# A mixture-of-depths stage as a wave of four parts in two PSUM banks each

**Trace summary.** The page is one execution under the profiler, slowest core; times in us unless marked ns, Lnnn a source line. Parts: engine busy times, 40 slices in busy tenths (PEclk is TensorE's granted clock), DMA queues, the critical chain, the costliest instruction groups (busy, mean ns, idle before and its releaser), DMA issues. The chain is left out here.

```text
span 2141.8 us, 52378 instructions
## 1 busy us (share of the span) xinstructions
PE 1937.1 (90%) x17543; PEld 1368.4 (64%) x17543; DVE 1406.0 (66%) x3153; ACT 1132.4 (53%) x2463; POOL 804.9 (38%) x800
## 2 busy tenths in 40 slices
PE   7999889999889999999989999989999999984764
PEld 6999756666544444444437764468888888883543
DVE  4777679999735455455438954457777777774575
ACT  4777578888733333333326633345656665652233
POOL 1111178888623333333334410024444444441020
PEclk9999879999979999999999989999999999995776
DMA  4522211211123121211110017742232222211002
GB/s 173 151 39 39 35 50 52 57 53 51 40 89 116 79 80 40 79 79 44 74 40 0 0 79 303 306 143 77 84 86 84 77 84 86 86 50 51 1 16 64
DMA packets 132798, 167.92 MB, mean 78 GB/s; under 512 B 7545, under 2 KB 121465, under 8 KB 122873
## 3 DMA queue, kind: packets, MB, share of 16 engines
q1 hardware_dynamic: 132004, 166.52, 24.0%
q10 hardware_dynamic: 720, 0.46, 0.1%
HBM read 117.90 MB, written 48.79 MB: 78 GB/s over the span
## 5 line engine op out<-in xcount | busy, mean ns | idle before, releaser
L1518 POOL TENSOR_TENSOR e_pn<-e_p,e_rc 128x1232 f32<-128x1232 f32 x64 | 219.5, 3429 | 179.1 <-DVE e_rc L1751 179.1
L882 POOL TENSOR_TENSOR c_gu<-c_tb,c_sg 128x512 f32<-128x512 f32 x128 | 161.8, 1264 | 332.3 <-PE c_ps_y L927 164.9
L1016 ACT ACTIVATE c_sg<-c_ps_a 128x512 f32<-128x512 f32 x160 | 95.5, 597 | 239.5 <-PE c_ps_b L912 239.4
L1603 PE MATMUL e_ps<-e_vo,EW 128*128 128x128 f32 x1280 | 175.2, 277 | 2.9 <-ACT EW L1671 2.9
L1572 PE MATMUL e_ps<-cT,e_g 128*128 (+1 forms) x1024 | 166.8, 296 | 5.2 <-ACT EW L1658 5.2
L911 PE MATMUL c_ps_a<-c_h,w_c_w 128*128 128x512 f32 x320 | 167.3, 604 | 0.0
L1671 ACT ACTIVATE EW<-e_ps 128x512 f32<-128x512 f32 (+1 forms) x192 | 99.9, 522 | 123.7 <-PE e_ps L1592 123.7
L912 PE MATMUL c_ps_b<-c_h,w_c_w 128*128 128x512 f32 x320 | 164.3, 595 | 0.0
L927 PE MATMUL c_ps_y<-c_gu,w_c_w 128*128 128x512 f32 x320 | 163.3, 592 | 0.5 <-POOL c_gu L882 0.5
L1603 PEld LDWEIGHTS e_ps<-e_vo,EW 128*128 128x128 f32 x1280 | 160.3, 193 | 3.8 <-issue 3.8
L1559 PE MATMUL e_ps<-EW,e_xT 128*128 128x308 f32 x512 | 147.8, 429 | 12.4 <-ACT EW L1658 12.4
(11 more groups left out here) (383 smaller groups left out, 4525.0 us busy)
## 6 DMA issues: line engine op xcount, KB each, us to landing
e_vo<-vo_dram SPq DMA_DIRECT2D x64, 640.0 KB, 4.6
vo_dram<-e_vb SPq DMA_DIRECT2D x38, 1024.0 KB, 3.9
c_cb<-cb_dram SPq DMA_DIRECT2D x32, 1024.0 KB, 5.6
b_vb<-ctxb_dram SPq DMA_DIRECT2D x64, 208.0 KB, 2.4
XT<-xT_dram SPq DMA_DIRECT2D x1, 3584.0 KB, 12.3
a_xa<-x_dram SPq DMA_DIRECT2D x1, 3584.0 KB, 21.8
sums_dram<-a_xa SPq DMA_DIRECT2D x14, 256.0 KB, 3.6
X<-sums_dram SPq DMA_DIRECT2D x7, 512.0 KB
```

Of the source, the lines that this page charges most:

```text
L882: nc.gpsimd.tensor_tensor(gu[:, i % GR, :], tb[:, i % 2, :], sg[:, q, :], ALU.mult).then_inc(gp_sb, 1)
L1518: nc.gpsimd.tensor_tensor(pn[:, s % 2, 0:SC, :], p[:, s % 2].rearrange("p h k -> p k h"), rc[:, s % 2].unsqueeze(1).to_broadcast([S, SC, H ...
L1603: last = nc.tensor.matmul(ps_y[:, 0:D], pT[:, s % 2, j, :], vo[:, s, j, :], start=j == 0, stop=j == PC - 1)
```

**Old kernel.**

| what | value |
|---|---|
| time, median of 3 runs | 2140.18 us (2138.52 to 2142.51) |
| time of the profiled execution | 2143.59 us |
| its span | 2141.8 us |
| PE busy | 1937.1 us (90%) |
| DVE busy | 1406.0 us (66%) |
| ACT busy | 1132.4 us (53%) |
| POOL busy | 804.9 us (38%) |

**Computes.**

```python
weights = (x @ router_w)[..., 0] + router_b[0]
topv, topi = jax.lax.top_k(weights, 16)
sel_mask = (weights > topv[:, -1][:, None]).astype(x.dtype)
sel_idx = jnp.sort(topi[:, :15], axis=1)
x_sel, w_sel, m_sel = ...                    # the rows, their weights, their mask
hn = rmsnorm(x_sel, ln1)
q, kk, v = rope(heads(hn @ wq)), rope(heads(hn @ wk)), heads(hn @ wv)
a = softmax(q @ kk.T / sqrt(8) + m_sel)
x1 = x_sel + (a @ v).reshape(b, 15, 128) @ wo
x2 = x1 + gelu(rmsnorm(x1, ln2) @ w1) @ w2
out = zeros.at[bidx, sel_idx].set(x2 * w_sel[..., None]) + x * (1.0 - sel_mask)[..., None]
x = layernorm(x + out)
```

**Modification.** Only `phase_f` and one constant change. The two pairs become a wave of 15 stages and 18 steps: in step t every part p with 0 <= t - p < 15 does its stage t - p, in the order of the parts, on each engine. Every part has tiles of its own and two PSUM banks. The queries' spread goes into `GM`, whose gather is over by then. Scores are made in tiles of 32 x 32 of the array, so that the keys are spread over 4 heads instead of 16, all by VectorE. The weighting of the rows before the scatter makes 2 copies instead of 8, and the scatter contracts over 32 partitions instead of 128. The seven large constants are loaded after the round trip's DMAs have been issued. ScalarE takes over the two scalings of the transposed rows and the scale and floor under the root.

```diff
@@ phase_f
-        ps = f.ps("ps", [128, 2, 4, 512])
-        pairs = [(0, 1), (2, 3)]
+        ps = f.ps("ps", [128, PARTS, 2, 512])
+        def at_stage(t):
+            return [(p, t - p) for p in range(PARTS) if 0 <= t - p < STAGES]     # STAGES = 15
@@ sync
-            for dst, src in items:
-                sp.dma_start(dst, src).then_inc(landed, 16)
+            for dst, src in soon:
+                sp.dma_start(dst, src).then_inc(soon_in, 16)
             sp.wait_ge(pk_sb, 1)
             sp.dma_start(scratch[:], pack[:]).then_inc(pk_out, 16)
             sp.wait_ge(pk_out, 16)
             sp.dma_start(packed, flat).then_inc(pk_in, 16)
+            for dst, src in later:
+                sp.dma_start(dst, src).then_inc(landed, 16)
@@ vector
-                            spread_keys(vec, s, 0, 8).then_inc(km_sb, 1)
+            def spread_keys(p):
+                done(dve, qT_sb, p)
+                vec.tensor_tensor(kM[:, p], kT[:, p].rearrange("p (b k) -> p b k", k=K16).unsqueeze(2).to_broadcast([D, OB, 4, K16]),
+                                        w["head"][:].unsqueeze(1).unsqueeze(3).to_broadcast([D, OB, 4, K16]), ALU.mult).then_inc(kb_sb, 1)
-                    vec.tensor_tensor(VM[:, s].rearrange("p b g d -> p g b d"), x2[:, s].unsqueeze(2).to_broadcast([R, PG, NB, D]),
-                                      wM[:, s].unsqueeze(3).to_broadcast([R, PG, NB, D]), ALU.mult).then_inc(pm_sb, 1)
+                vec.tensor_tensor(xw[:, p], x2[:, p].unsqueeze(2).to_broadcast([R, PG, 2, D]),
+                                        wP[:, p].unsqueeze(3).to_broadcast([R, PG, 2, D]), ALU.mult).then_inc(xw_sb, 1)
-                vec.tensor_scalar(var[:, s], ms[:, s], 1.0 / D, 1e-6, ALU.mult, ALU.add).then_inc(sem, 1)
+            for t in range(STAGES + PARTS - 1):
+                for p, at in at_stage(t):
+                    if at == 0:
+                        select(p)
+                        mean(p, xs_sb, ms_sb)
+                    if at == 2:
+                        rotate(p)
...
+                    if at == 5:
+                        centre(p)
+                    if at == 8:
+                        attended_rows(p)
+                    if at == 11:
+                        final_rows(p)
+                    if at == 12:
+                        add_rows(p, 0, sa_ps, ra_sb)
+                    if at == 13:
+                        add_rows(p, 1, sb_ps, rb_sb)
+                for p, at in at_stage(t):
...
+                    if at == 3:
+                        spread_keys(p)
+                    if at == 5:
+                        sums(p)
+                        normalize(p)
+                    if at == 11:
+                        weigh(p)
...
@@ tensor
+            def scores(p):
+                ...
+                for jj in range(2):
+                    if jj == 1:
+                        pe.wait_ge(s_ps, 16 * p + 8)
                     for g in range(PG):
-                            last = mm(ps[rows, s, 3, 256 * g:256 * g + 256], qM[:, s, g, R * b + rows.start:R * b + rows.stop],
-                                      kM[:, s, g, b].rearrange("p h k -> p (h k)"), start=b % 2 == 0, stop=b % 2 == 1)
+                        for odd in range(2):
+                            for c in range(4):
+                                for i in range(2):
+                                    j, b = 2 * i + jj, 2 * c + odd
+                                    rows, k = window(b), slice(32 * j, 32 * j + 32)
+                                    last = mm(ps[rows, p, i, 128 * g + 64 * jj:128 * g + 64 * jj + 64],
+                                              GM[k, p, g, R * b + rows.start:R * b + rows.stop],
+                                              kM[k, p, NB * g + b].rearrange("p h k -> p (h k)"), start=odd == 0, stop=odd == 1)
+            def scatter(p, half, sem):
+                for g in range(PG):
+                    for i in range(2):
+                        k = slice(64 * half + 32 * i, 64 * half + 32 * i + 32)
+                        last = mm(ps[:, p, i, 256 * g:256 * g + 256], GT[k, p, g, :], xw[k, p, g].rearrange("p b d -> p (b d)"),
+                                  start=True, stop=True)
-                            last = mm(ps[:, s, 2 * g + i, :], GT[:, s, g, :], VM[:, s, 4 * i:4 * i + 4, g, :], start=True, stop=True)
```

More of the change, by code:

```diff
@@ L1905, in phase_f @@
-        block = f.block()
-        pairs = [(0, 1), (2, 3)]
[L1908 to L1916, removed]
+        floor = f.sb("floor", [R, 1])
@@ L1938, in _, with lower @@
         def _(pool):
[L1939 to L1949, removed]
+            nc.gpsimd.memset(GM[:, 2:4], 0.0).then_inc(zero_pool, 1)
+            def lower(p):
+                done(pool, ga_ps, p)
+                pool.wait_ge(k_sb, 1)
+                b = slice(OB * p, OB * p + OB)
+                nc.gpsimd.tensor_tensor(st.X[:, b, :], st.X[:, b, :],
+                                        keep[:, b].unsqueeze(2).to_broadcast([S, OB, D]), ALU.mult).then_inc(xk_sb, 1)
+            pool.wait_ge(soon_in, 16 * len(soon))
+            for t in range(STAGES + PARTS - 1):
+                for p, at in at_stage(t):
+                    if at == 6:
+                        lower(p)
         @block.vector
@@ L2017, in scale_rows, with operands @@
-            def scale_rows(p, s, src, std_sem, rs_sem, sem):
-                done(dve, std_sem, p)
-                vec.reciprocal(rs[:, s], std[:, s]).then_inc(rs_sem, 1)
-                done(dve, rs_sem, p)
[L2021 to L2026, removed]
+            def operands(p):
+                dve.wait_ge(g_sb, 1)
+                if p < 2:
+                    dve.wait_ge(zero_act, 1)
+                else:
+                    dve.wait_ge(zero_pool, 1)
+                for g in range(PG):
+                    last = vec.tensor_copy(diag(p, g), G[:, PG * p + g, :].rearrange("p (b k) -> p b k", b=NB))
+                last.then_inc(gm_sb, 1)
@@ new lines, in mean, with scale_rows, rotate @@
+            def mean(p, ready, sem):
+                done(dve, ready, p)
+                vec.tensor_reduce(ms[:, p], sq[:, p], AX.X, ALU.add).then_inc(sem, 1)
+            def scale_rows(p, src, ready, rs_sem, sem):
+                done(dve, ready, p)
+                vec.reciprocal(rs[:, p], std[:, p]).then_inc(rs_sem, 1)
+                done(dve, rs_sem, p)
+                vec.tensor_tensor(hn[:, p], src[:, p], rs[:, p].unsqueeze(2).to_broadcast([R, PG, D]), ALU.mult).then_inc(sem, 1)
+            def rotate(p):
+                done(dve, qk_ps, p)
+                done(dve, sel_sb, p)
+                src = ps[:, p, 1, :].rearrange("p (g e i) -> p g e i", g=PG, i=4)
+                for dst, which in ((qc, 0), (qs, 1)):
+                    seq(vec.tensor_tensor(dst[:, p].rearrange("p g e t i -> p g (e t) i"), src,
+                                          csr[:, p, :, which].unsqueeze(2).to_broadcast([R, PG, 4 * H, 4]), ALU.mult))
+                settle()
+                rot = qk[:, p].rearrange("p g w h t i -> p (g w h) t i")
+                c, r = (t[:, p].rearrange("p g e t i -> p (g e) t i") for t in (qc, qs))
+                seq(vec.tensor_tensor(rot[:, :, 0], c[:, :, 0], r[:, :, 1], ALU.subtract))
+                vec.tensor_tensor(rot[:, :, 1], c[:, :, 1], r[:, :, 0], ALU.add).then_inc(qk_sb, 1)
@@ L2028, in constants, with statistics @@
+            def statistics(p, half, ready):
+                done(dve, ready, p, 2)
+                for g in range(PG):
+                    for k in range(4):
+                        b = OB * p + NB * g + 4 * half + k
+                        vec.bn_stats(st.STATS[:, b, :], st.X[:, b, :]).then_inc(st_sb, 1)
             def constants(p):
-                dve.wait_ge(st_sb, OB * (p + 1))
-                done(dve, zs_sb, p - 2)
-                t, own = p % 2, slice(OB * p, OB * p + OB)
+                dve.wait_ge(st_sb, stats_by[p])
+                own = slice(OB * p, OB * p + OB)
@@ L2163, in _, with normal @@
-            for p in (2, 3):
-                shift(p)
+            def normal(p):
+                dve.wait_ge(zr_sb, 2 * p + 2)
                 for b in range(OB * p, OB * p + OB // 2):
@@ L2167, in _ @@
                                       ALU.subtract, ALU.mult).then_inc(by_dve, 1)
+            stats_by = {}
+            counted = 0
+            operands(0)
+            kept()
+            for t in range(STAGES + PARTS - 1):
+                for p, at in at_stage(t):
[5 more added lines that the diff above has]
+                    if at == 3:
+                        dve.wait_ge(landed, 16 * len(later))
+                        done(dve, v0_ps, p)
+                        own_values(p, 0, 0).then_inc(v0_sb, 1)
+                    if at == 4:
+                        done(dve, v1_ps, p)
+                        own_values(p, 1, 0).then_inc(v1_sb, 1)
+                        done(dve, v2_ps, p)
+                        own_values(p, 2, 1).then_inc(v2_sb, 1)
```

(246 more changed lines are left out.)

533 lines of the change are left out of this document (161 added, 372 removed).

**Outcome.** New time over old: 0.9774, so faster.

| | before | after |
|---|---|---|
| time, median | 2141.30 us (2138.52 to 2142.51, 4 runs) | 2091.73 us (2088.43 to 2098.06, 4 runs) |
| ratio to before, 95% interval | | 0.9774 (0.9748 to 0.9800) |
| time of the profiled execution, its span | 2143.59 us, 2141.8 us | 2098.06 us, 2096.1 us |
| last sublayer: first DMA issue to the first matmul behind the round trip | 16.4 us | 13.0 us |
| from there to the end of the last matmul | 168.5 us | 129.1 us |

The kernel is 49.6 us faster by the medians, 48.4 by the ratio. The three stretches are counted from the first DMA issue of the sublayer (1933.45 us before, 1935.61 us after), since what runs ahead of it isn't touched and shifts by some us from one execution to the next; their ends are the start of the last matmul plus 0.6 us. Together they are 47.9 us less: 3.4 in the head, 39.4 in the middle, 5.0 in the tail.

What follows compares the result with a forecast made beforehand. Neither TensorE nor VectorE was taken as full; the chain runs back and forth between them. Head 3, pairs 28 and tail 6 make about 37 us off 2140: 2103 us, 2080 to 2125 in 8 of 10 cases.

Steps and rivals of the forecast that it cites:

- one part's wait can be filled with another's matmuls: Last sublayer's two windows: four parts staggered by a stage fill TensorE's waits, about 47 us idle of 168.
- The middle: The two pairs' stretch of the last sublayer: 115 us TensorE work plus 25 idle, 140 in place of 168.
- 64 small matmuls a part instead of 32: Scores in the last sublayer: more and smaller matmuls were to cost about 6 us more.
- The head: Start of the last sublayer: seven constants' DMA issues put behind the write of the chosen rows, 3 us less.
- The tail: After the last matmul: statistics, norm and output with one part left to finish, 18 us for 24, 6 less.
- The way to the other side: Last sublayer's fixed order leaves round trips unfilled: wave and tail 198 us against 192, time 2143; slower by over 0.2%: 0.07.
- Each step lasts as long as its slowest round trip: Each of the wave's 18 steps may last its slowest stage's round trip, 11 us, with nothing filling it.
- Some 11 us less of VectorE work: Last sublayer: keys' spread from 2048 to 1024 columns on VectorE, weighting from 2048 to 512, some 11 us less.

**Why the prediction came close, and which term was mis-sized.**

The forecast was 2103 us, 37 us less than before, with 2080 to 2125 as its range; measured were 2091.7 us and 49.6 less.

**The main cause.** The order of the stages, a staggered wave of four parts instead of two pairs, is the largest single part of the gain, about half of it. With everything that the change made lighter, but the stages run in two pairs as before and the first pair's norm inside the second, the kernel took 2121.4 us, a ratio to before of 0.9895; the wave has 0.9774, so the order brings 26 of the 48 us (19 to 33 by the intervals). With the old spread, scores, weighting and scatter put back in that paired order the ratio was 0.9946: these four bring 11 us together, give or take 6, and rather less, as VectorE's share of the spread took 3.36 us a part in that run where the kernel before has 2.28. What is left, 12 us, is in constants loaded later, root and scalings on ScalarE, separate tiles and the mask's matmuls moved behind the gathers. The traces place 3.4 of it in the head, and the other 8 weren't split by a run; the kernel before has 5.6 us of the mask's matmuls ahead of its first gather.

**How the order works.** The step "one part's wait can be filled with another's matmuls" held, but it names only a part. Pairs and wave run the same 1282 TensorE instructions in the middle. It lasts 150.5 us in pairs, with 37.1 us of TensorE idle and 113.4 busy at a mean granted clock of 0.68; in the wave 129.1 us, with 27.5 idle and 101.6 busy at 0.75. So 9.6 us came from idle time and 11.8 from shorter busy time, and 5.1 more from the tail (23.5 to 18.4 us). For the busy time, 113.4 x 0.68 / 0.75 is 102.8, so the clock could account for nearly all of it, but that isn't shown. With all four parts in the same stage at once the same 1282 instructions took 108.5 us at 0.68, 4.9 less than in pairs with no higher mean clock.

**The term that was mis-sized.** The middle was put at 115 us of TensorE work and 25 idle, 28 us less than before; it measured 101.6 and 27.5, 39.4 less. The idle time was nearly right, the work 13 us too high. The 115 were 121 less some 7 for the scatter and plus 6 for the scores, with 5 taken off for a higher clock. The scatter gave 5.6. The scores, charged 6 us more, took 8.3 us against 8.2. Here the counting was off too: "64 small matmuls a part instead of 32" sets calls in the program against records in the trace, and in records it is 128 instead of 32. They cost nothing because tiles of 32 x 32 in different rows and columns of the array run side by side: a record lasts 272 ns on average, and 64 of them lie in 0.85 us, below. The Trainium skill's page "TensorEngine Tiling (Array Packing)", section Key Properties, says that tiles operate independently, and the trace agrees. The rest of the middle's matmuls, which had the same work before and after, took 13.9 us less where 5 had been taken off. The attention's product went from 14.0 to 9.7 us and the feed-forward's first layer from 11.1 to 8.8, at a mean clock of 0.75 for 0.71; the copies of the values ran against it, 16.1 to 21.6 us. How much of the 13.9 is the clock, and how much is matmuls that overlap their neighbours, stays open.

**The head.** Forecast 3 us from seven DMA issues moved behind the round trip; 3.4 us measured from the first issue to the first matmul. That they are so close is luck in part. The moved issues gave 2.0 (the write starts 5.25 us after the first issue, not 7.20): seven times about 0.47 is 3.3, but one of the issues that stayed lasted 1.68 us. The write then landed in 1.69 us, where it had taken 3.18; these 1.5 us were in no term.

**The tail.** Forecast 18 us, measured 18.4. It is the stagger that makes it: with all four parts in the same stage at once the middle was as short (126.0 us), but 45.3 us followed the last matmul and the kernel took 2110.5 us.

**The way to the other side.** "Each step lasts as long as its slowest round trip", at 11 us a step, did not come about: the 18 steps and the tail took 147.5 us, 8.2 a step, and the fixed order left 27.5 us of idle time and no more.

**The spread and the weighting.** "Some 11 us less of VectorE work" came out as 10.0 (9.2 to 2.8 and 9.1 to 5.5), and what either part is worth was measured with less certainty than the sum. With the weighting and the scatter of before put back into the wave the kernel took 2101.0 us, 6.6 us slower by the ratios, with 8 either way. With the keys over 16 heads and 12 us more VectorE work in the middle it took 2097.2, 1.5 us slower by the ratios and within the measurement; there TensorE waited 5.7 us longer, and a higher granted clock made up for it, part of it in a stretch that the edit doesn't touch. So the wider spread isn't shown to be free.

The weighting stands late, where the wave's chain runs on VectorE alone, from 2059.5 us to beyond the last matmul. This is the timeline of the wave there (start us, us, engine, line, operation):

```profile
2059.96 0.69 DVE L2110 TENSOR_TENSOR mod_sc<-mod_hn,mod_wP 128x512 f32<-128x512 f32 x1
...
2065.12 2.48 DVE L2128 TENSOR_TENSOR X<-mod_ps,X 128x512 f32<-128x512 f32 x4
...
2067.51 0.41 DVE L2120 TENSOR_TENSOR mod_hn<-mod_ps,mod_x 128x256 f32<-128x256 f32 x1
...
2067.65 3.13 PE L2471 MATMUL mod_ps<-mod_sc,mod_GT 32*128 32x256 f32 x16 [3.81 <-DVE X L2128]
...
2067.96 0.69 DVE L2110 TENSOR_TENSOR mod_sc<-mod_hn,mod_wP 128x512 f32<-128x512 f32 x1
...
2068.57 1.64 DVE L2135 BATCH_NORM_STATS2 STATS<-X 128x6 f32<-128x128 f32 x8
```

The last two parts' scatter (16 of its records in 3.13 us) waits between the halves for VectorE to add the rows and free the banks. With the old weighting and scatter in the wave the two weightings that answer to these are longer:

```profile
2057.12 2.29 DVE L2110 TENSOR_TENSOR mod_VM<-mod_hn,mod_wM 128x2048 f32<-128x2048 f32 x1
...
2066.72 2.29 DVE L2110 TENSOR_TENSOR mod_VM<-mod_hn,mod_wM 128x2048 f32<-128x2048 f32 x1
```

From the first of them to the end of the span it is 39.4 us there and 36.1 in the wave: 3.2 us more, which is twice the 1.60 that a weighting grew by. So for these two parts every us on VectorE moves the end. The rest of what the old work costs lies ahead of them, where the scatter on TensorE (20.0 against 8.7 us in all) stands on the chain as well.

**What to carry to other kernels.**

When one stage after another is done for a few parts and the chain passes from engine to engine, more parts in flight shorten the middle, and a stagger between them hides their statistics, norm and output: ask separately how long the middle and the tail become. Work off an engine surely counts where the chain runs through that engine alone, here late in the wave on VectorE. Where it seems to cost nothing, look at the other engine's idle time and clock before calling it hidden, and compare the clock in a stretch that the edit doesn't touch. When TensorE's idle time is filled, re-price its busy time too, by rows at the clock that it will get.

**What the runs showed of the hardware that was not expected.**

Small tiles run close together. These are two batches of scores in the wave's timeline, 64 records each, first at a granted clock of 0.5, then at 1.0:

```profile
2005.76 1.18 PE L2423 MATMUL mod_ps<-mod_kM,mod_GM 32*32 32x64 f32 x64
...
2026.24 0.85 PE L2423 MATMUL mod_ps<-mod_kM,mod_GM 32*32 32x64 f32 x64
```

That is 18 and 13 ns a record. The Trainium skill's page "TensorE: Matmul & The Clock Gate", section "Wait — 56ns, not 53.3ns?", has matmuls start no closer than about 25 ns apart; this trace doesn't agree, and it decides here.

The granted clock fell while small tiles ran, from 1.0 to 0.5, without an idle stretch ahead. The 128 records in the third window are the third part's scores (columns as in the windows above):

```profile
2013.00:2015.00 2.00, 2.00 (x43) 1.62 (x42) 1.06 (x2) 1.24 (x4) 0.00 (x0) 1.00 0.00 0
2015.00:2017.00 2.00, 1.64 (x41) 1.34 (x38) 1.93 (x5) 0.40 (x2) 0.00 (x0) 1.00 0.02 4
2017.00:2019.00 2.00, 1.76 (x128) 1.48 (x128) 0.97 (x1) 0.58 (x1) 0.00 (x0) 0.82 0.03 8
2019.00:2021.00 2.00, 2.00 (x14) 1.59 (x6) 1.61 (x4) 0.00 (x0) 0.00 (x0) 0.50 0.00 0
```

That small tiles lower the clock isn't shown, and other rows speak against it. The fourth part's scores ran at 1.00 throughout, and at the second part's, which start at 2005.76 us, the clock had fallen before they began, after TensorE had been idle for 3.38 us:

```profile
2026.00:2028.00 2.00, 1.76 (x131) 1.43 (x129) 0.00 (x0) 0.95 (x3) 0.00 (x0) 1.00 0.04 8
...
2004.00:2005.00 1.00, 0.29 (x2) 0.29 (x3) 1.00 (x2) 0.00 (x0) 0.00 (x0) 0.82 0.00 0
2005.00:2006.00 1.00, 1.00 (x25) 0.67 (x31) 1.00 (x2) 0.14 (x1) 0.00 (x0) 0.50 0.00 0
```

The middle's means don't settle it either. With the scores on 128 rows the wave had 0.83 instead of 0.75, but 0.81 against 0.65 ahead of the first score; and with small tiles and the old scatter it had 0.80.

A copy on VectorE took ten times as long beside a fill on GpSimd. In the wave the copy of 64 x 16 numbers started 2.4 us into GpSimd's fill, took 1.60 us, and ended when the fill did:

```profile
1935.61 3.94 POOL L1944 MEMSET mod_GM<- 128x4608 f32 x1 [12.34 <-POOLq L50]
...
1937.97 1.60 DVE L1984 COPY mod_pack<-mod_top 64x16 f32<-64x16 f32 x1
```

Before, beside a fill of the same size on ScalarE alone, it took 0.15 us (in the wave ScalarE has such a fill at that time as well):

```profile
1933.47 4.04 ACT L2173 ACTIVATE mod_GM<-identity 128x4608 f32<-128x4608 f32 x1 [5.75 <-PEq L50]
...
1935.81 0.15 DVE L1975 COPY mod_pack<-mod_top 64x16 f32<-64x16 f32 x1
```

All seven traces with the fill on GpSimd have 1.60 us. The other VectorE instructions beside the fill kept their times: the second search for the largest values took 0.29 us in both. The Trainium skill's page "GPSIMD Engine Reference", section 1. Specifications, says that GpSimd shares its SBUF interfaces with VectorE and contends with some forms of its instructions; the trace agrees, with this one copy. The fill wasn't moved back in a run, so what it costs the kernel is open; the choice stood ready at 1939.89 us, 1.0 us before its write was issued, behind the constants' issues.
